# A decoder layer's token pipeline, written out in full instead of looped

## The diff under test

`pipeline`, which every engine calls, no longer has a loop: all 39 steps are emitted as straight code. In a `Step` whose number is a Python integer every wait value and every address is a constant.

```diff
         def pipeline(eng, step):
-            for n in range(HEAD):
-                step(Step(eng, n // 2, n % 2))
-            with eng.Fori(HEAD // 2, NT // 2) as half:
-                for q in range(2):
-                    step(Step(eng, half, q))
-            for n in range(NT, STEPS):
+            for n in range(STEPS):
                 step(Step(eng, n // 2, n % 2))
```

## The program it belongs to

```python
x = x + _L0_attn_ref(_layernorm(x), wq, wk, wv, wo, fq1_w, ..., norm_w)
x = x + _L0_xattn_ref(_layernorm(x), ctx, ctx, Wq, bq, Wk, bk, Wv, bv, Wo, bo)
x = x + _L0_ffn_ref(_layernorm(x), norm_w, gate_w, w13, w2, shared_gate_w, shared_up_w, shared_down_w)

# attention 1: 16 heads of 16; q and k each a product of two small projections; causal, no softmax
s = jnp.einsum('bhncd,bhnmd->bhncm', qc, kc); s = jnp.where(mask, s, 0.0)
o = jnp.einsum('bhncm,bhnmd->bhncd', s, vc); o = o * rsqrt(mean(o * o) + EPS) * norm_w
# attention 2: for each token, over the 16 heads of that token
score = jnp.einsum('bshd,bsgd->bshg', Q, K)
attn = jnp.einsum('bshg,bsgd->bshd', softmax(score), V)
# FFN: 32 experts, 4 for each token, a bounded number of rows for each expert, and a shared expert
topk_w, topk_ids = jax.lax.top_k(softmax(x @ gate_w.T), 4)
out = residual + routed + silu(x @ shared_gate_w) * (x @ shared_up_w) @ shared_down_w
```

## The kernel as it stood

| what | value |
|---|---|
| time, median of 3 runs (lowest to highest) | 1192.61 us (1189.1 to 1193.74) |
| the profiled execution: its own time, its span | 1186.32 us, 1184.6 us |
| PE busy (weight loads beside it) | 947.7 us, 80% (758.2 us, 64%) |
| DVE, ACT, POOL busy | 653.6, 522.4, 437.0 us |
| chain that ended last: PE, DVE, "issue", ACT | 65%, 11%, 10%, 6% |
| instruction queue q8: packets, MB | 41, 0.67 |
| instruction queue q14: packets, MB | 18, 0.15 |

### Its profile

How to read it: one execution, slowest core, us unless ns; L and a number is a source line. 1 busy time by engine, 2 the same in 40 slices (tenths; PEclk the granted TensorE clock), 3 DMA queues, 4 the chain that set the end, 5 groups by cost and what they waited for, 6 DMA issues and landing times.

```text
span 1184.6 us, 41590 instructions
## 1 busy us (share of the span) xinstructions
PE 947.7 (80%) x14427; PEld 758.2 (64%) x14428; DVE 653.6 (55%) x2006; ACT 522.4 (44%) x1894; POOL 437.0 (37%) x485
## 2 busy tenths in 40 slices
PE   2668898889999999999999866368888898888400
PEld 2547677668787778787787655346666676666200
DVE  1114565648686867787878566323333333333498
ACT  1235454446465656556565432124444444444200
POOL 4000022343444434444353535714444444444300
PEclk9778988989999999999999887669999989999755
DMA  7995143311111111111111213123344434444498
GB/s 244 428 424 210 41 145 104 104 50 30 45 36 49 31 40 40 49 31 49 31 49 36 73 55 109 54 69 125 128 132 131 136 118 132 133 133 130 163 331 271
DMA packets 82971, 138.86 MB, mean 117 GB/s; under 512 B 14560, under 2 KB 67424, under 8 KB 80864
## 3 DMA queue, kind: packets, MB, share of 16 engines
q1 hardware_dynamic: 62688, 66.64, 19.2%
q0 software_dynamic: 17920, 37.84, 9.2%
q10 hardware_dynamic: 2304, 33.56, 6.7%
HBM read 62.29 MB, written 75.69 MB: 116 GB/s over the span
## 4 chain that ended last, share of the span: by engine, by line
PE 65%; DVE 11%; issue 10%; ACT 6%; DMA 3%; POOL 3%; DVEq 1%; ACTq 1%; SPq 0%; POOLq 0%
PE S L734 7%; PE QQ L715 6%; PE KK L715 6%; PE TA L530 6%; PE S L530 5%; PE QQ L543 5%; PE KK L543 5%; PE TB L660 3%; PE TB L521 3%; DVE w L1227 3%; PE KK L619 2%; PE S L605 2%; PE TA L526 2%; DMA x_t<-in_x 2%; PE QQ L588 2%
## 5 line engine op out<-in xcount | busy, mean ns | idle before, releaser
L1328 POOL DMA_INDIRECT results<-v_s,dcol x160 | 153.5, 959 | 186.5 <-DVE v_s L1189 116.9
L1285 POOL DMA_INDIRECT expert_rows<-hrow,slot x128 | 124.2, 970 | 184.5 <-DVE slot L1105 144.1
L1292 POOL DMA_INDIRECT token_lists<-tid,slot x128 | 123.0, 961 | 39.0 <-issue 39.0
L1300 POOL TENSOR_TENSOR resid<-resid,y 128x256 f32 (+1 forms) x32 | 23.3, 729 | 263.6 <-DVE y L1037 238.0
L734 PE MATMUL S<-w,v_t 128*128 x320 | 106.4, 415 | 0.7 <-DVE v_s L1189 0.7
L1189 DVE COPY v_s<-S 128x256 f32<-128x256 f32 x160 | 67.9, 425 | 61.1 <-PE S L734 50.3
L715 PE MATMUL QQ<-w,kblk 128*128 x320 | 87.6, 399 | 0.0
L715 PE MATMUL KK<-w,kblk 128*128 x320 | 84.6, 387 | 0.0
L1119 DVE MAX8 top<-TB 128x8 f32<-128x32 f32 x32 | 6.4, 200 | 140.6 <-ACT eg L857 140.6
L834 ACT ACTIVATE r_a<-mv_a 128x1 f32<-128x1 f32 x32 | 6.5, 203 | 161.7 <-DVE mv_a L1096 159.1
L543 PEld LDWEIGHTS QQ<-xT,w 128*128 128x128 f32 x512 | 68.2, 208 | 2.8 <-ACT xT L754 0.9
(11 more groups left out here) (228 smaller groups left out, 2305.8 us busy)
## 6 DMA issues: line engine op xcount, KB each, us to landing
expert_rows<-resid ACTq DMA_DIRECT2D x16, 2048.0 KB, 27.2
soft<-expert_rows SPq DMA_DIRECT2D x160, 128.0 KB
w<-results SPq DMA_DIRECT2D x32, 512.0 KB, 4.6
w<-in_w SPq DMA_DIRECT2D x5, 2048.0 KB
x_t<-in_x SPq DMA_DIRECT2D x32, 128.0 KB
c_t<-in_ctxT SPq DMA_DIRECT2D x32, 128.0 KB
out<-soft SPq DMA_DIRECT2D x32, 128.0 KB, 3.5
results<-v_s,dcol POOLq DMA_INDIRECT x160
```

The costliest lines, as they stand in the source:

```text
L1285: gp.indirect_dma_start(out=expert_rows_d, out_offset=bass.IndirectOffsetOnAxis(ap=slot[:, st.par(C3), k:k + 1], axis=0), in_=hrow[:, st.p ...
L1292: gp.indirect_dma_start(out=list_d, out_offset=bass.IndirectOffsetOnAxis(ap=slot[:, st.par(C3), k:k + 1], axis=0), in_=tid[:, st.par(C3), ...
L1328: gp.indirect_dma_start(out=results_d, out_offset=bass.IndirectOffsetOnAxis(ap=dcol[:, st.par(SCATTER, 8):st.par(SCATTER, 8) + 1], axis=0) ...
```

## Timing with the edit

Slower: a run takes 4.2% more time than it did.

| | before | after |
|---|---|---|
| time, median (lowest to highest) | 1193.17 us (1189.1 to 1195.78) | 1241.08 us (1240.63 to 1247.39) |
| ratio, 95% interval | | 1.0416 [1.0379, 1.0452] |
| span of the profiled execution | 1184.6 us | 1239.0 us |
| PE busy in it | 947.7 us | 966.1 us |
| packets on instruction queue q8, q14 | 41, 18 | 105, 39 |

The change costs 48 us between the medians. The two profiled executions lie 54.4 us apart, because the one before was quicker (1186.32 us) than any of its timed runs.

A forecast was written before the change was run, and what follows sets the result against it. TensorE was taken to bound the pipeline. 22 steps at 2 us gave 44 us, less about 8 us saved, +36 us: 1228 us, with a range of 1185 to 1275 us.

The forecast's parts named there:

- The direction and the mechanism: Looped steps written out: slower by over 0.5% (chance 0.73), TensorE halting in small-matmul runs, wide matmuls then at lower clock.
- The size of a step: Each rewritten looped step on TensorE: halts plus time lost at the lower clock, 2 us on average.
- The halt itself: Inside runs of small matmuls, TensorE waiting for instructions: 1 to 1.5 us in most of the rewritten steps.
- the clock: Wide matmuls behind a halt: as much again as the halt lost at the lower clock, in some steps.
- The number of steps: All 22 looped steps were taken as rewritten and paying for instruction fetch, 22 x 2 = 44 us.
- the discount: Rewritten steps should be hit by less than the 4.4 us of already written-out ones; 2 us taken.
- the 4.4 us that steps 7 to 11 showed: Five written-out steps, 146.38 to 264.54: 23.6 us each, 4.4 more than a looped one.
- the next step, also executed for the first time: Step from 264.54 to 283.52, loads nearly over: 18.98 us, no more than a looped one.
- the experts' weight loads in that stretch: From 146.38 to 264.54 they share the DMA engines with the steps, so rewritten steps should lose less than 4.4 us.
- The saving of 8 us for branches and register work: Looped steps on TensorE: eleven branches and register arithmetic removed, 0.2 to 0.5 us a step, about 8 us used.
- The net: Whole kernel: 44 us of added cost less about 8 us saved, +36 us.
- The rival, that the fetch always keeps ahead in quiet traffic: Rewritten steps under light DMA traffic: only the saving is left, about 1186 us; faster by over 0.5% had chance 0.17.

## Review

### Why the prediction was right, and which of its steps were not

The main cause of the outcome is TensorE's instruction fetch. With TensorE's code alone written out the kernel was 1.0439 [1.0383, 1.0495] of the one before, with the other four engines' alone 0.9984 [0.9947, 1.0022], and the whole change is 1.0416 [1.0379, 1.0452]. The loop of two steps was quick because TensorE kept its body: no instruction packet came in its 20 measured steps, 64 came in the same steps written out, and each of the 20 new halts ended 1.20 to 1.54 us after one of them had landed. A loop of four steps, whose body was fetched in every turn, took 1.0498.

**The direction and the mechanism held.** The prediction took the cost from steps that the kernel before already had written out: halts inside runs of small matmuls, then wide matmuls at the lower clock. So it came: 20 halts in 20 steps, 26.8 us, and TensorE busy 25.9 us longer at a granted clock of 0.92 instead of 1.00.

**The size of a step was too small: 2 us forecast, 2.7 measured between the two profiled executions** (54.8 us over 20 steps, half of it halts, half the clock), or 2.4 if the 48 us between the medians are spread over the 20 steps. The halt itself was right, 1.3 us where 1 to 1.5 was said; the clock was underrated, 1.3 us in the mean and not "as much again in some".

**The number of steps was too large: 22 forecast, 20 measured.** The loop's first turn, steps 10 and 11, had to be fetched before the change too (7 packets in these two steps), so only the 20 steps behind it pay anew. That gives 54.8 us where 22 x 2 = 44 was forecast.

**The reasons for the discount were wrong, and that it was due at all was luck.** The forecast went down from the 4.4 us that steps 7 to 11 showed, for two reasons. One was that "the next step, also executed for the first time" took only 18.98 us. That was a miscount. The first gate matmuls, at 146.38 us, belong to step 6, so the five steps end at step 11, which is the end of the loop's first turn; the step of 18.98 us is step 12, the start of the second turn, whose code was already there. It showed the price of kept code and said nothing of fresh code. The other reason was the experts' weight loads in that stretch. In the written-out kernel with these loads moved to steps 20 to 23, the same five steps fell by 0.4 us each and no more, to 23.2, which is within the scatter between two traces (0.6 us a step where neither had loads). Without the two reasons the sum would have been 22 x 4.4 - 8 = 89 us. What was true is that the five steps were not typical: two of them took 26.0 and 25.8 us, and a written-out step in the quiet stretch took 22.1 (442.07 / 20). Step times come in a pattern there, with the longest step of about 26 us at steps 11, 20 and 29 of the written-out kernel. Its period of nine steps would suit 16 KB packets lying differently over the runs in each step (64 packets over 20 steps is 3.2 a step, about 29 in nine steps; an estimate, and the link is not shown).

**The saving of 8 us for branches and register work was not found.** With the other four engines written out the kernel took 0.2% less, by the interval anything from 0.5% less to 0.2% more; for TensorE alone no run separates the saving from the fetch. Outside the 20 steps little changed in sum: step 11's gate matmuls began 1.8 us later, and from step 31's on the kernel took 2.2 us less (54.8 + 1.8 - 2.2 = 54.4 us). In that last part the step behind the loop, written out in both kernels, took 25.9 us before (651.85 to 677.80 us) and 20.0 us after (708.43 to 728.46 us).

**The net was off by 12 us of 48**: 36 forecast, 48 measured between the medians. The rival, that the fetch always keeps ahead in quiet traffic (1186 us), falls. In the quiet stretch of the written-out kernel, with the DMA engines 13% busy, there were 20 such halts in 20 steps.

How quickly the code comes can be estimated from the written-out kernel with the 64 small matmuls of stage T1 issued twice. Its additional packet for each step cost 2.2 us of halts, and 1.9 us of matmuls (busy 117.0 - 55.5 us, over 32 steps) ran beside it: 4.1 us for 16 KB in the midst of a run that uses them up in 1.9. In the written-out kernel's trace the packets around one halt, at 303.22 us, start at 301.86 and 305.65 us, which agrees, and in the whole trace no two start less than 3.27 us apart. With 3.2 packets in a step of 22 us the mean need is far lower; it is the dense run that overtakes the supply. The Trainium skill, "Runtime: NRT & Kernel Launch", Instruction fetch mechanics, says that the sequencer fetches the next 16 KiB page by itself while the present one runs, and that this is mostly hidden. The trace agrees with the page size (1.72 MB in 105 packets) and not with the last half: 26.8 us of halts in 20 steps were not hidden.

The same section says that a taken branch to code outside a small window stalls the fetch, and that this is one reason why kernels prefer full unrolling. The stall shows here: a jump back to code that was gone cost 2.7 us, four times in the loop of four steps. The preference does not hold here: a jump back to code that was kept cost no packet, and unrolling it away made the kernel 4.2% slower.

### What to carry to other kernels

A loop whose body TensorE keeps is worth more than the branches that it costs: look whether the instruction queue carries packets in the looped stretch. If it carries none, expect unrolling to add halts where many small matmuls stand in a row, as in this kernel; a longer body, of four steps instead of two, did the same. When a forecast rests on one step of a trace, first count which step it is.

### What the runs showed of the hardware

- TensorE kept a loop body of about 6.4 packets (two steps at 3.2; 102 KB in units of 1024 bytes) and fetched nothing from the second turn on. A body of about 8.4 packets (the same with the T1 matmuls twice, one packet more a step; 134 KB) was fetched again every turn. So the limit lies between (both sizes are estimates from the packets of the written-out kernels). The Trainium skill, "Runtime: NRT & Kernel Launch", Instruction fetch mechanics, gives TensorE 128 KiB for its instructions; these runs agree with that, as it lies between the two sizes.
- Past the limit a loop of two steps was worse than straight code: with the T1 matmuls twice, 1.2109 looped against 1.1567 written out, with 153 packets against 137.
- Halts of 1.3 us in a run of small matmuls cost nearly as much again behind them, at the lower clock: +25.9 us busy for +26.8 us of halts.
- Each of the 20 halts of the written-out kernel ended 1.20 to 1.54 us after an instruction packet had landed. The six halts (11.6 us) with only the other four engines written out had no packet near them, and their cause is open.
- Doubling the busiest run of small matmuls added 32 packets and 70 us of halts for 61.5 us of work.
